# Attention with channel attention: the first head states are turned and split ahead of the second channel scores, and the next rows are picked earlier

### Which function is being tuned?

```python
enc = encoder_hidden_states[:, :end_pos, :]      # 124 keys
ca = encoder_hidden_states[:, end_pos:, :]       # 4 tokens
query = hidden_states @ Wq
keyt = enc @ Wk
valt = enc @ Wv
hs = _mha(query, keyt, valt)
ca_q1 = jnp.einsum('btc,th->bch', ca, Wq_ca)
ca_q1 = ca_q1[:, indices, :]                     # 128 of 192 channels
ca_hs1 = _mha(ca_q1, residual, residual)
ca_q2 = ca_hs1 @ Wq
ca_k2 = ca @ Wk_ca
ca_v2 = ca @ Wv_ca
ca_hs2 = _mha(ca_q2, ca_k2, ca_v2)
out = (hs + ca_hs2) @ Wout + b_out + residual
```

### What was edited?

On TensorE, in all pairs but the first, the turn of the first head states (`turn_hidden(at, 0)`) goes ahead of the channel scores of unit 1. On ScalarE the copy of the high part goes ahead of the exponentials of unit 0, and on VectorE the subtraction goes ahead of the maxima of unit 1. The pick of the next pair's channel rows goes from behind the end of the third softmax to a place behind the maxima of unit 2.

```diff
@@ ScalarE, later_part
                 if more:
                     high_ctx(at)
+                high_hidden(at, 0)
                 exps_turned(unit(at, 0))
-                high_hidden(at, 0)
                 copy_tiles(at, 0)
                 high_hidden(at, 1)
                 exps_turned(unit(at, 1))
@@ VectorE, body
-                maxima(unit(at, 1), S)
                 if not first:
                     low_hidden(at, 0)
+                maxima(unit(at, 1), S)
                 split_max(at, 1)
@@ VectorE, body
                 if first:
                     values_out(3)
                     front(at, "KT2")
+                if more:
+                    pick_ca(at.lin(2, 2))
                 if more and not first:
                     finish(at, 1, 1 - at.par)
                 norm(at, 1)
@@ VectorE, body
                 if more:
                     softmax3_end(at)
-                    pick_ca(at.lin(2, 2))
                     front(at, "MsT")
                 norm(at, 2)
@@ TensorE, later_part
                 scores_turned(at, 0)
+                turn_hidden(at, 0)
                 channel_scores(unit(at, 1), at, 1)
-                turn_hidden(at, 0)
                 weigh_tiles(at, 0)
                 turn_hidden(at, 1)
                 project(at, 0)
```

### What does the profiler show before the change?

One profiled execution on the slowest core, in us unless ns is written; L12 is line 12 of the kernel. 1 busy time (PEld: TensorE's weight loads), 2 busy tenths in 40 slices (PEclk: granted clock), 3 DMA queues, 4 the chain that ended last, 5 costly groups with the idle time before them and its releaser, 6 DMA issues.

```text
span 235.1 us, 6138 instructions
## 1 busy us (share of the span) xinstructions
PE 217.6 (93%) x2012; PEld 187.9 (80%) x2012; DVE 159.2 (68%) x463; ACT 136.4 (58%) x458; POOL 55.1 (23%) x137
## 2 busy tenths in 40 slices
PE   7979999991999999999999999999999999999883
PEld 2679777991788987899689968997899789977672
DVE  4876755781485778486948784878668776777632
ACT  4633866462436673767474748485648654864750
POOL 3340217301500251034203330315030602100010
PEclk9985999998599999999999999999999999999999
DMA  7993061997006200450034002510152002000001
GB/s 225 277 249 129 0 178 20 212 198 193 0 31 195 68 1 4 139 151 0 0 118 158 9 0 64 170 51 0 56 167 63 0 28 84 0 1 31 28 3 56
DMA packets 11798, 19.73 MB, mean 84 GB/s; under 512 B 1462, under 2 KB 7830, under 8 KB 11782
## 3 DMA queue, kind: packets, MB, share of 16 engines
q1 hardware_dynamic: 11215, 18.53, 28.6%
q10 hardware_dynamic: 567, 0.99, 1.4%
HBM read 14.28 MB, written 2.62 MB: 72 GB/s over the span
## 4 chain that ended last, share of the span: by engine, by line
PE 76%; DMA 7%; SPq 5%; DVE 4%; ACT 3%; issue 3%; POOL 1%; DVEq 0%; ACTq 0%; POOLq 0%
PE bank_a L1094 12%; PE bank_d L1297 10%; PE bank_d L1352 7%; PE turned L1089 6%; PE scores L1250 6%; PE bank_d L1094 6%; SPq L374 4%; DMA wk<-in_Wk 4%; PE bank_a L1183 4%; PE turned L1239 3%; DMA xT<-in_x_cols 3%; PE bank_d L1141 3%; PE scores L1255 3%; PE scores L1223 3%; PE bank_d L1089 2%
## 5 line engine op out<-in xcount | busy, mean ns | idle before, releaser
L629 ACT ACTIVATE probs<-scores,neg_max 128x124 f32<-128x124 f32 x128 | 44.5, 377 | 9.4 <-DVE neg_max L847 9.4
L847 DVE TENSOR_REDUCE neg_max<-scores 128x4 f32<-128x512 f32 (+1 forms) x64 | 40.5, 674 | 7.0 <-PE scores L1255 4.4
L1297 PE MATMUL bank_d<-v_sb,probsT 124*128 124x40 f32 x256 | 32.1, 281 | 0.0
L1297 PEld LDWEIGHTS bank_d<-v_sb,probsT 124*128 124x128 f32 x256 | 31.7, 197 | 0.1
L618 ACT ACTIVATE probsT<-turned 128x512 f32<-128x512 f32 x32 | 17.4, 597 | 21.1 <-PE turned L1239 21.1
L629 ACT ACTIVATION_READ_ACCUMULATOR probs<-scores,neg_max 128x1 f32 x128 | 28.3, 221 | 0.0
L1094 PE MATMUL bank_a<-xT_r,wq_r 128*128 128x256 f32 x192 | 26.4, 287 | 0.0
L1094 PEld LDWEIGHTS bank_a<-xT_r,wq_r 128*128 128x128 f32 x192 | 23.4, 188 | 1.8 <-issue 1.4
L1352 PE MATMUL bank_d<-wout_r,hsT_r 128*128 128x320 f32 x128 | 23.1, 319 | 1.0 <-DVE hsT_r L945 1.0
L532 ACT ACTIVATE probsT<-turned 124x512 f32<-124x512 f32 x32 | 18.0, 624 | 7.1 <-PE turned L1089 7.1
L470 POOL TENSOR_TENSOR xT_r<-xT,xT_r 128x256 fp32r<-128x256 f32 x21 | 14.7, 728 | 24.9 <-ACT xT_r L532 24.9
(11 more groups left out here) (134 smaller groups left out, 425.4 us busy)
## 6 DMA issues: line engine op xcount, KB each, us to landing
xT<-in_x_cols SPq DMA_DIRECT2D x8, 384.0 KB, 3.7
x_h<-in_x_heads SPq DMA_DIRECT2D x8, 360.0 KB, 3.6
x_sb<-in_x SPq DMA_DIRECT2D x8, 320.0 KB, 3.1
vw_stack<-vw_part SPq DMA_DIRECT2D x16, 160.0 KB, 4.2
out<-out_sb SPq DMA_DIRECT2D x16, 160.0 KB, 1.8
ctxT<-in_ctx_cols SPq DMA_DIRECT2D x8, 256.0 KB, 4.5
wqT<-in_WqT ACTq DMA_DIRECT2D x1, 506.2 KB, 8.5
wout<-in_Wout SPq DMA_DIRECT2D x1, 480.0 KB, 6.3
```

What stands on the lines that cost most here:

```text
L629: last = nc.scalar.activation(probs[:, h, 0:keys], scores[half][:, k * keys:(k + 1) * keys], ACT.Exp, bias=neg_max[:, h:h + 1], accum_out= ...
L847: v.tensor_reduce(neg_max[:, 4 * half:4 * half + 4], scores[half][:, 0:4 * keys].rearrange("q (h k) -> q h k", h=4), AX.X, ALU.max, negate ...
L1297: last = mm(dst[:, h * D:(h + 1) * D], probsT[0:keys, h, :], v_sb[0:keys, at.par, b, HEAD_ORDER[h] * D:(HEAD_ORDER[h] + 1) * D], start=Tru ...
```

### What were the times without the change?

| | value |
|---|---|
| median of 3 runs | 239.89 us (234.76 to 242.61) |
| profiled execution | 236.87 us, span 235.1 us |
| TensorE matmul busy | 217.6 us, 93% |
| VectorE busy | 159.2 us, 68% |
| ScalarE busy | 136.4 us, 58% |
| GpSimd busy | 55.1 us, 23% |
| chain that ended last: TensorE's share | 76% |
| one pair in the middle, from one end of the first output sum to the next (119.66 to 144.07) | 24.4 us |
| the four copies of `pick_ca` in that pair (from 128.73) | 0.91 us |

### Faster or slower?

Change in run time: +3.1%.

The changed kernel takes 242.6 us (median of 4 runs, 241.27 to 246.04); the kernel before, with one more run, stands at 237.49 us (234.76 to 242.61). The ratio is 1.031, with a 95% interval of 1.016 to 1.046: slower by about 3%, though the interval does not quite exclude less than 2%. The ratio is larger than that of the two medians because it compares fast executions alone (234.76 and 235.09 us before, 241.27, 241.36 and 243.84 us after, 7.2 us apart on average) and leaves out slow ones, such as that of 246.04 us, whose mean granted clock was 0.958 instead of 0.974 in the profiled one. The profiled execution took 241.36 us, with a span of 239.6 us against 235.1 us.

The account below looks back on a forecast made before the run. The prediction took TensorE, almost never idle in the middle pairs, to bound the kernel through its work order and added waits. 239.9 + 8.4 (7 x 1.2), less about 1 us of slack, gave 247.5 us, range 241.5 to 251.5 us.

Parts of the forecast that it names:

- The turn of the second head states starts 1.2 us later: Middle pairs: ScalarE's copy, VectorE's subtraction and the maxima in sequence delay TensorE's turn from 137.51 to about 138.7.
- What follows is released by work that moves by the same amount, so nothing gives it back: Projection, stack turn and token scores behind the turn of the second head states: the 1.2 us delay stays whole.
- 7 x 1.2 = 8.4 us: Loss over the seven pairs that have the changed part, at some 1.2 us each.
- slack elsewhere: Unlocated slack in the kernel, taken off the forecast sum at about 1 us.
- The weighing of tiles is held up by the exponentials: Middle pairs: ScalarE's 1.09 us of exponentials wait for turn and copy, end at 137.9, and delay TensorE's weighing.
- The early pick brings nothing: Moving 0.91 us of VectorE work into its 2.54 us of idle time gains nothing, or some tenths in all.
- The strongest way to the other side: VectorE's chain behind the picks bounds the pair; 0.91 us returns in six or seven pairs, at about 242 us.
- The time of 247.5 us: Forecast for the whole changed kernel: 239.9 + 8.4, less about 1 us for slack; range 241.5 to 251.5 us.

### Why was the prediction right, and which step was off?

The main cause of the measured outcome: the maxima of unit 1 (the second channel attention of a pair of sequences), for which TensorE stands, end 1.17 us later in a middle pair (3.43 instead of 2.26 us behind the first weight load of the turned scores), and seven of the eight pairs have this part. On VectorE they stand behind a subtraction that waits for ScalarE's copy of the first head states, and on TensorE their scores come later. Each pair became 0.87 us longer. Putting only VectorE's order back took the pair from 25.26 to 24.74 us and the kernel from a ratio of 1.031 to 1.011 of before; moving only TensorE's turn of the first head states ahead of the channel scores cost 0.38 us a pair (24.77 against 24.39 us) and a ratio of 1.010. The two shares, 0.52 and 0.38 us, make up the 0.87 us that a pair lost to within 0.03 us. It is the pair length that separates them: the intervals of the ratios overlap (0.998 to 1.024 with VectorE's order put back, 1.016 to 1.046 without). The share of VectorE's order depends on ScalarE's: where the copy stayed behind the exponentials, VectorE's order alone made the pair 1.39 us longer (25.78 us, where the clock did not fall), so the early copy made the early subtraction cheaper.

The table follows one pair in each trace. "End of the maxima" is counted from the first weight load of the turned scores (for instance 138.52 + 1.28 - 136.37 = 3.43 in the changed kernel), "rest" from there to the first token scores.

| kernel | end of the maxima | rest | pair |
|---|---|---|---|
| before | 2.26 | 3.69 | 24.39 |
| TensorE's turn first, alone | 2.59 | 3.68 | 24.77 |
| changed, but VectorE's order as before | 2.59 | 3.69 | 24.74 |
| changed | 3.43 | 3.35 | 25.26 |
| VectorE's subtraction first, alone (the pair without a fall of the clock) | 3.88 | 3.33 | 25.78 |

The pair follows the sum of the first two columns: 5.95 us before, 6.78 us after (0.83 us more; the pair grew by 0.87). In the last row the sum is 7.21, 1.26 us more than before, and 0.16 us are added by the token scores at the start of that pair, which still ran at a lower clock (0.87 instead of 0.71 us). What the rows show behind the maxima is a chain over two engines: TensorE turns the second head states, forms the first product of the output sum, then two turns and three more products, and turns the stack of split maxima; VectorE places the result and subtracts the second head states; TensorE starts the token scores. The splitting itself is not what is waited for: it had ended 0.29 us before the turn of the stack in the kernel before (138.68 + 0.20 against 139.17) and 0.16 us before it in the changed one (140.82 + 0.20 against 141.18), and that turn starts 0.52 or 0.53 us behind the start of the three products in the pair shown of each kernel.

Point by point:

- *The turn of the second head states starts 1.2 us later, since the copy (0.49 us), the subtraction (0.55 us) and the maxima (1.29 us) now follow each other.* Right: counted from the weight load of the turned scores it starts at 3.48 us (139.85 - 136.37) instead of 2.32 us (137.51 - 135.19), so 1.16 us later.
- *What follows is released by work that moves by the same amount, so nothing gives it back.* This step missed. From the turn of the second head states to the token scores it took 3.63 us before (137.51 to 141.14) and takes 3.30 us now (139.85 to 143.15). The subtraction of the first head states used to follow the maxima, and the first product of the output sum is written into the bank that this subtraction reads (`hsT0` and `out0` share one), so the program makes it wait. Before, the subtraction ended at 137.92 and the product started at 138.25, 0.74 us behind the start of the turn; in the changed kernel the subtraction is long over, and the product starts at 140.28, 0.43 us behind it. From there to the turn of the stack (0.92 and 0.90 us) and on to the token scores (1.97 us in both) nothing differs. So the moved work left the stretch behind the maxima, and a third of a microsecond comes back in a middle pair. That the bank is what held the product is read from the program and from these rows; no run took that wait away by itself. The sum of 7 x 1.2 = 8.4 us was thus too large: the seven pairs cost 5.4 us. Of these 3 us, about 7 x 0.33 = 2.3 us are this give-back; the rest is mostly that the first and the last of the seven pairs lost only 0.54 and 0.65 us. The prediction took off about 1 us for slack elsewhere without naming it.
- *The weighing of tiles is held up by the exponentials.* It is (0.62 us of waiting in each pair), but this wait does not set the end: with VectorE's order put back in the changed kernel it was still there, and the pair was as long as with TensorE's order alone, where it was not (24.74 and 24.77 us).
- *The early pick brings nothing.* Right: alone it measured a ratio of 1.000 (0.995 to 1.005) and left the pair at 24.39 us.
- *The strongest way to the other side: the pair is bound by VectorE's work behind the picks, so the earlier pick gives back most of the loss, at about 242 us.* It did not happen, by the same measurement: the earlier pick alone gave nothing. That the measured 242.6 us lies near this number is a coincidence.
- *The time of 247.5 us.* It started from 239.9 us, the median of three runs; with one more run the kernel before stands at 237.49 us, and beside the experiments it stood at 236.77 us. The forecast rise was 7.6 us (the terms give 8.4 - 1 = 7.4), the measured one 5.1 us between the medians. About half of the 4.9 us by which the forecast was too high comes from the start, the other half from the rise. The forecast ratio, 247.5 / 239.9 = 1.032, is almost the measured 1.031; since the loss of the seven pairs was put at 8.4 instead of 5.4 us, that closeness is in part luck.

The Trainium skill, "Perfetto Trace Analysis", section "Optimization Strategy", advises to find the gaps on the engine that is being optimised and which instruction ends them. The trace agrees as far as it goes: the two gaps that the change opened or widened on TensorE are found that way (0.62 us for the exponentials, 0.46 us for the maxima). Which of them costs time took the runs: the one for the maxima marks the path that set the pair, and the one for the exponentials cost nothing.

ScalarE's order was not run alone. The changed kernel with VectorE's order put back and the kernel before with TensorE's order alone (pairs of 24.74 and 24.77 us) differ in it and in the pick, so next to nothing remains for it while VectorE takes the maxima first.

### What carries over to other kernels?

On an engine that works down its list in order, as VectorE did here, an instruction put ahead of another brings all its own waits with it: price a swap by what the moved instruction waits for (here 0.86 us), not by its length (0.56 us) alone. Then follow the delayed result to its last consumer, and check whether the moved work has left that path, since then a part of the delay comes back. Here a delay of 1.16 us made a pair 0.87 us longer. And when TensorE shows a new wait, don't take it for the cause until a run has removed it or another has left it in place without loss.

### What was not expected of the hardware?

TensorE's clock fell after a short stand. The windows of the kernel with VectorE's order alone, around one such place (columns as above):

```profile
168.60:170.40 1.80, 0.00 (x1) 0.00 (x0) 1.71 (x3) 0.38 (x1) 0.48 (x1) 1.00 0.00 0
170.40:172.00 1.60, 1.56 (x11) 1.35 (x12) 1.15 (x6) 0.49 (x1) 0.00 (x0) 1.00 0.00 0
172.00:173.00 1.00, 1.00 (x6) 1.00 (x5) 0.93 (x5) 0.00 (x0) 0.00 (x0) 0.54 0.00 0
173.00:174.00 1.00, 1.00 (x7) 1.00 (x5) 1.00 (x3) 0.00 (x0) 0.00 (x0) 0.50 0.00 0
```

The engine stood still for 1.8 us, ran on at the granted clock of 1.00 until about 172, and then at 0.50, which is 1.2 instead of 2.4 GHz, until about 175.5; five projection matmuls took 1.45 us where they take 0.98 us in a pair without the fall. The whole trace has six stands of 1.83 or 1.84 us. The clock fell behind three of them (those that end at 115.98, 143.24 and 170.44) and stayed at 1.00 behind the other three (those that end at 90.21, 197.64 and 223.31), so the length of the stand alone does not decide it. In the changed kernel, whose two stands in a pair are 0.62 and 0.46 us with matmuls between them, the clock stayed at 1.00 in all four middle pairs, and so it did in the middle pairs of the other four traces. That the stand brings the fall is thus likely, but what decides it is not shown. The two levels agree with the Trainium skill, "TensorE: Matmul & The Clock Gate", section "What's actually happening", which has the clock of TensorE at either half or full rate, depending on its activity. The falls are a second price on top of the wait: three times about 1.4 us, of the 15.05 us that the seven pairs of this kernel lost. A third part has nothing to do with the stands. Behind the last token scores this trace took 25.96 us (226.34 to 252.3) where the kernel before took 20.92 us (214.18 to 235.1), with a granted clock of 0.50 from 240 us on; the trace with the early pick alone, which has no such stands, took the same 25.96 us there (212.44 to 238.4), also at 0.50. The first token scores started 2.89 us earlier than in the kernel before, which makes the 17.2 us between the spans.
